# The opening of a graph-attention kernel reordered, and its last store moved to another queue

## The chip, the cores and the metric

The kernel runs on one core of a Trainium2 chip. The metric is the device time of one execution in microseconds. Before the change the median of three runs is 1751.27 us (1749.91 to 1752.59).

## What is computed

The inputs are x (2048 x 256), a sparse adj (2048 x 2048), and the weights Wq, Wk, Wv (256 x 2048, so 8 heads of 256) and Wout (2048 x 256). All are float32. The reference, cut:

```python
h = jnp.maximum(_layernorm(x, axis=-1), 0.0)
q = (h @ Wq).reshape(H, n, d)          # k and v likewise, H = 8, d = 256
a = jnp.einsum('hnd,hmd->hnm', q, k) * d ** -0.5
a = a + adj + adj
mask = adj == 0.0
a = jax.nn.softmax(jnp.where(mask, -1000000.0, a), axis=-1)
a = jnp.where(mask, 0.0, a)
out = jnp.einsum('hnm,hmd->hnd', a, v)
return x + out.transpose(1, 0, 2).reshape(n, H * d) @ Wout
```

## The kernel before

**Numbers.** Every float32 operand of a product is split into a high and a low float16 part, and three products (high-high, high-low, low-high) are added. ScalarE makes the high part, VectorE the low part. Before a weight is split it is scaled by a power of two that comes from the sum of its squares: ScalarE squares (`squares`, `wo_square`), TensorE adds over the partitions with a matmul against ones (`sum_squares`), and VectorE makes the scale in a chain of small instructions (`scale_of` for Wq, Wk, Wv, `wo_scale` for Wout).

**The opening (head 0).** Wq, Wk and Wv are loaded in four pieces each. TensorE projects Q in 8 units and K in 8 units (`project_first`), each a bank of 512 columns and 12 matmuls. Then come V and its product with this head's rows of Wout, called F here, in the order `VF` = V0, V1, F0, V2, F1, V3, F2, F3, two units each (`project_v`, `fold`). There are four banks (`work`). A bank is used again when VectorE has made the low part of the unit in it four units earlier (`units_first`, `units_v`; semaphore `bank_free`). F0 also waits for `wo_split`, which is given by VectorE's `wo_low(0)`.

**A head after that.** Its 2048 rows are 16 tiles of 128. For a tile, `scores` runs 24 matmuls into the four banks (two halves). On VectorE, `softmax_shift` adds the bias and takes the row maximum, half by half, and writes the shift. ScalarE does `exp` and `split_p` (the high part of the probabilities). GpSimd (head 0) or VectorE (later heads, `low_part`) makes the low part. SyncE transposes both parts by DMA (`turn_hi`, `turn_lo`), strictly in the order high, low, high, low. `apply` multiplies the transposed tile with V times Wout: 16 matmuls of 512 columns with the high part and 16 of 256 with the low part, mixed, or first all high ones and then all low ones when its argument `high_first` is set. VectorE adds the result to y (`update_y`). TensorE scores two tiles ahead of the one it applies: scores(2), apply(0), scores(3), apply(1), and so on. Tiles are counted from 0 here.

**The bias.** In head 0 the bias of each tile is made from adj. ScalarE scales it (`bias_part` in four parts for tile 0, `bias_tile` for the others), and VectorE makes the mask (`mask_tile`) and merges it (`bias_tile`). ScalarE issues the loads of adj (1 MB a tile, `load_raw`), and GpSimd stores the bias of every other tile in head 0 to memory (`store_bias`).

**What sets the order.** Each engine runs a list written out by hand at the end of its function; nothing is scheduled by a planner. Engines run their lists in order and wait on semaphores. The results leave through GpSimd, one DMA for each of the 16 tiles of y, in the last head.

Of the kernel before, what the change touches and what calls it, by code (L numbers as in the profile page):

```python
# [6 lines left out]
def preln_graph_attention(nc, x, adj, wq, wk, wv, wout, out):  # L7
# [4 lines left out]
    ds = bass.ds  # L12
# [3 lines left out]
    H = wq.shape[1] // D  # L16
    R = N // H
    KC = D // P
    T = N // P
# [31 lines left out]
    with ctx:  # L51
# [128 lines left out]
        out_stored = sem("out_stored")  # L180

# [18 lines left out]
        def _(sp):  # L200
# [57 lines left out]
            with sp.Fori(0, T // 2) as j:  # L258
                pair(H - 1, j)

        @block.gpsimd
        def _(pool):
# [93 lines left out]
            with pool.Fori(0, T // 2) as c:  # L356
                for u in range(2):
                    pool.wait_ge(y_free, T * (H - 1) + 2 * c + u + 3)
                    pool.sem_inc(pool_steps, 1)
                    pool.dma_start(out_t[ds(c, 1), u].rearrange("o r d -> (o r) d"),  # L360
                                   y[:, ds(2 * c + u, 1), :].rearrange("p o d -> p (o d)")).then_inc(out_stored, 16)
            pool.wait_ge(out_stored, 16 * T)
# [4 lines left out]
        def _(pe):  # L367
# [42 lines left out]
            def project_first():  # L410

                for w in range(2):
                    for s in range(CP):
                        pe.wait_ge(w_split[w], s + 1)
                        for dc in range(KC):
                            use = KC * (CP * w + s) + dc
                            pe.wait_ge(bank_free, use + 1)
                            project(use % 4, w, s, P * dc)
                        if s == (1, CP - 2)[w]:
                            pe.wait_ge(w_squared[w + 1], CP)  # L420
                            if w == 1:

                                pe.wait_ge(wo_squared, 1)
                            sum_squares(CP * (w + 1), CP + w).then_inc(w_summed[w + 1], 1)
# [67 lines left out]
            def head(h, last):  # L492
                if last:
                    pairs(h, 0, T // 2 - 1)
                else:
                    pairs(h, 0, T // 2 - 1)
# [11 lines left out]

            pe.wait_ge(const_set, 5)
# [8 lines left out]
            head(0, False)  # L518
# [5 lines left out]
        def _(act):  # L524
# [225 lines left out]
            squares(2, 3)  # L750
            wo_square(0)
            units_first(1, 1)
# [3 lines left out]
            units_first(1, 3)  # L756
            w_high(2, 2)
            units_v(0, VF[0:1])
            w_high(2, 3)
            units_v(0, VF[1:2])  # L760
            wo_high(0)
# [27 lines left out]
        def _(dve):  # L789
# [44 lines left out]
            def wo_scale(g):  # L834

                if isinstance(g, int) and g == 0:
                    dve.wait_ge(w_summed[2], 1)
                else:
                    dve.wait_ge(wo_summed, g)
# [50 lines left out]
            def units_first(w, s):  # L890
                dst = (qT, kT)[w]
                for dc in range(KC):
# [140 lines left out]
            def two_tiles(kind, h, i):  # L1033
                for u in range(2):
                    t = 2 * i + u
                    adj = kind == "first" and not (isinstance(t, int) and t == T - 3) or kind == "second" and u == 0
                    if kind == "first":
                        softmax_shift(kind, h, t + 2, i + 1, u)
                    else:
# [60 lines left out]
            units_first(1, 3)  # L1100
# [55 lines left out]
```

## Time and profile before

| | |
|---|---|
| median of three runs | 1751.27 us |
| the profiled execution, its own time | 1749.53 us |
| its span in the profile | 1747.7 us |
| TensorE busy | 96% of the span |
| VectorE busy | 65% |
| ScalarE busy | 47% |
| GpSimd busy | 8% |
| mean granted clock of TensorE | 0.994 |

The profiled execution's own time is 1.83 us above its span, and 1.74 us below the median of the runs. Busy shares are means over the span. The first 110 us differ from the rest: TensorE is busy 4.25 us of the first 20, and between 6.3 and 9.3 us of each 10 us from 40 to 110 us.

### The profile page before, as it was taken

What the parts mean: (1) busy time and instruction counts of PE and PEld (TensorE: products, weight loads), DVE (VectorE), ACT (ScalarE), POOL (GpSimd) and SP (SyncE); (2) the same over time, 40 slices, a digit from 0 to 9 for tenths busy, and PEclk for the clock granted to TensorE, in tenths of its full rate; (3) what the DMA queues carried; (4) which work ended last, traced back from release to release, by engine and by line L of the source; (5) the groups of instructions that cost most, each with busy time, mean ns of one, the idle gap of its engine ahead of it and who ended that gap; (6) DMA issues with size and microseconds to landing.
All of it is one profiled execution on the core that took longest, in us unless ns stands there. A gap on an engine that the chain in (4) does not pass through costs nothing.

```text
span 1747.7 us, 30308 instructions
## 1 busy us (share of the span) xinstructions
PE 1683.2 (96%) x10264; PEld 1007.0 (58%) x10264; DVE 1129.9 (65%) x2033; ACT 828.7 (47%) x864; POOL 131.2 (8%) x151
## 2 busy tenths in 40 slices
PE   5789999989999999999999999999999999999997
PEld 4545558545585556745576555765557555585554
DVE  5689976677756665566655766557665666655664
ACT  7577764466544434344344443344443444444332
POOL 0044440100001000010000100001000000000000
PEclk9899999999999999999999999999999999999999
DMA  7189983599926896288943888348982589817885
GB/s 253 55 218 251 240 216 103 145 237 251 245 53 172 202 208 153 54 206 203 215 110 86 211 208 215 73 120 213 214 209 57 141 206 208 199 48 178 215 208 120
DMA packets 568433, 302.28 MB, mean 173 GB/s; under 512 B 542912, under 2 KB 545472, under 8 KB 549952
## 3 DMA queue, kind: packets, MB, share of 16 engines
q1 hardware_dynamic: 546048, 147.10, 44.7%
q10 hardware_dynamic: 18144, 132.13, 20.9%
q0 software_dynamic: 4192, 22.55, 4.1%
q14 instruction: 36, 0.29, 0.0%
q8 instruction: 13, 0.21, 0.0%
HBM read 146.80 MB, written 18.87 MB: 95 GB/s over the span
## 4 chain that ended last, share of the span: by engine, by line
PE 74%; issue 7%; DMA 7%; DVE 5%; ACT 5%; POOL 1%; SPq 0%; DVEq 0%; ACTq 0%; POOLq 0%
PE yps L474 19%; PE yps L477 10%; PE work L464 9%; PE work L465 9%; PE work L463 9%; DMA pT<-p_sp 5%; PE work L393 4%; PE work L395 4%; PE work L394 4%; PE work L405 2%; PE work L407 2%; PE work L406 2%; DVE a L973 2%; ACT p_sp L610 1%; ACT bias L575 1%
## 5 line engine op out<-in xcount | busy, mean ns | idle before, releaser
L474 PE MATMUL yps<-vw,pT 128*128 128x512 f16 x2048 | 672.4, 380 | 21.4 <-DMA pT<-p_sp 21.4
L477 PE MATMUL yps<-vw,pT 128*128 128x256 f16 x2016 | 551.0, 273 | 0.0
L599 ACT ACTIVATE a<-a,shift,kappa 128x2048 f32<-128x2048 f32 x128 | 267.9, 2093 | 583.3 <-DVE shift L981 583.2
L973 DVE CUSTOM_DVE_ANT_0 a<-work,bias 128x1024 f32<-128x1024 f32 x256 | 311.6, 1221 | 175.1 <-PE work L465 147.3
L463 PE MATMUL work<-kT,qT 128*128 128x512 f16 x1024 | 388.2, 379 | 6.7 <-DVE half_max L973 6.7
L464 PE MATMUL work<-kT,qT 128*128 128x512 f16 x1024 | 388.1, 379 | 0.0
L465 PE MATMUL work<-kT,qT 128*128 128x512 f16 x1024 | 388.1, 379 | 0.0
L474 PEld LDWEIGHTS yps<-vw,pT 128*128 128x128 f16 x2048 | 201.3, 98 | 268.5 <-issue 29.9
L988 DVE TENSOR_TENSOR p_sp<-a,p_sp 128x2048 f16<-128x2048 f32 x112 | 256.2, 2287 | 28.0 <-ACT p_sp L610 28.0
L610 ACT ACTIVATE p_sp<-a 128x2048 f16<-128x2048 f32 x128 | 244.6, 1911 | 29.2 <-ACT mask_exp L601 16.5
L477 PEld LDWEIGHTS yps<-vw,pT 128*128 128x128 f16 x2016 | 197.7, 98 | 33.4
L1007 DVE SCALAR_TENSOR_TENSOR y<-yps,rdenom,y 128x256 f32 (+1 forms) x128 | 61.9, 484 | 209.8 <-PE yps L477 202.6
L463 PEld LDWEIGHTS work<-kT,qT 128*128 (+1 forms) x1024 | 100.2, 98 | 129.7 <-DVE half_max L973 7.0
L465 PEld LDWEIGHTS work<-kT,qT 128*128 (+1 forms) x1024 | 100.2, 98 | 120.8
L464 PEld LDWEIGHTS work<-kT,qT 128*128 (+1 forms) x1024 | 100.2, 98 | 107.2
L575 ACT ACTIVATE bias<-raw,s_bias 128x2048 f32<-128x2048 f32 x23 | 92.9, 4040 | 30.0 <-DMA raw<-in_adj_dram 14.9
L405 PE MATMUL work<-wo,vT 128*128 128x256 f16 x256 | 71.3, 279 | 8.8 <-DVE vw L887 5.2
L393 PE MATMUL work<-xT,wq_hi 128*128 128x256 f16 x256 | 71.0, 277 | 4.7 <-issue 3.9
L595 ACT ACTIVATE vT<-work 128x512 f16<-128x512 f32 x64 | 37.3, 594 | 80.3 <-PE work L395 80.3
L321 POOL TENSOR_TENSOR p_sp<-a,p_sp 128x2048 f16<-128x2048 f32 x16 | 68.0, 4248 | 67.1 <-ACT p_sp L610 67.0
L393 PE MATMUL work<-xT,wk_hi 128*128 128x256 f16 x256 | 70.5, 276 | 2.1 <-DVE kT L885 2.1
L407 PE MATMUL work<-wo,vT 128*128 128x256 f16 x256 | 71.4, 279 | 0.0
(114 smaller groups left out, 1731.1 us busy)
## 6 DMA issues: line engine op xcount, KB each, us to landing
bias<-bias_dram ACTq DMA_DIRECT2D x104, 1024.0 KB, 5.8
raw<-in_adj_dram ACTq DMA_DIRECT2D x22, 1024.0 KB, 5.3
bias_dram<-bias POOLq DMA_DIRECT2D x16, 1024.0 KB, 5.0
pT<-p_sp SPq DMA_TRANSPOSE x256, 4.5
vw<-in_L_gnn_Wq_dram SPq DMA_DIRECT2D x4, 512.0 KB, 7.2
a<-in_L_gnn_Wk_dram SPq DMA_DIRECT2D x4, 512.0 KB, 10.3
raw<-in_adj_dram SPq DMA_DIRECT2D x2, 1024.0 KB, 13.5
pT<-in_L_gnn_Wv_dram SPq DMA_DIRECT2D x4, 512.0 KB, 13.0
```

What stands on the lines that cost most here:

```text
L393: pe.matmul(o, hi, xT[:, 0, :, k, :], start=(k == 0), stop=False)
L407: last = pe.matmul(o, lo, wo[:, 0, k, :], start=False, stop=(k == KC - 1))
L463: pe.matmul(work[:, b, :], hi, kT[:, 0, k, cols], start=(k == 0), stop=False)
L464: pe.matmul(work[:, b, :], hi, kT[:, 1, k, cols], start=False, stop=False)
L465: last = pe.matmul(work[:, b, :], lo, kT[:, 0, k, cols], start=False, stop=(k == KC - 1))
L474: pe.matmul(yps[:, u, :], pT[:, u, 0, m, :], vw[:, m, :, :].rearrange("p s d -> p (s d)"), start=(m == 0), stop=False)
L477: last = pe.matmul(yps[:, u, D:2 * D], pT[:, u, 1, m, :], vw[:, m, 0, :], start=False, stop=(m == T - 1))
L575: act.activation(bias[:, u, :].rearrange("p (c r) -> p c r", c=H), raw[:, u, :].rearrange("p (r c) -> p c r", c=H), ACT.Copy, scale=s_bias ...
L599: act.activation(a[:, u, :], a[:, u, :], ACT.Exp, bias=shift[:, u:u + 1], scale=kappa[:, 0:1], accum_out=row_sum[:, u:u + 1])
L610: act.activation(p_hi, a[:, u, :], ACT.Copy).then_inc(p_hi_ready, 1)
L973: dve.tensor_tensor_reduce(a[:, u, cols], work[:, 2 * half:2 * half + 2, :].rearrange("p b n -> p (b n)"), bias[:, u, cols], 1.0, MASKED, ...
L988: dve.tensor_tensor(p_lo[u], a[:, u, :], p_hi, ALU.subtract).then_inc(p_split, 1)
```

## The change

The opening's lists on TensorE, ScalarE and VectorE are written in another order, one tile at the very end is treated otherwise, and the last of the 16 stores moves to SyncE. In parts:

1. The sum of squares for V is taken without Wout's. Wout's is a matmul of its own behind the last unit of K. ScalarE's `wo_square(0)` moves behind the high parts of K's piece 1.
2. `wo_scale(0)` on VectorE moves ahead of K's last unit. `wo_high(0)` and `wo_low(0)` move ahead of V's pieces 2 and 3.
3. VectorE takes the units of V and F in other groups: mask of tile 0 behind F0, bias of tile 0 behind V3.
4. `softmax_shift` of tile 0 moves ahead of VectorE's bias of tile 1.
5. TensorE's first `apply` runs with `high_first`. The first pair of tiles is written out for it.
6. In the last head, VectorE's low part of tile 14 moves from between the two halves of tile 15's maximum to behind its shift.
7. The store of y's last tile is issued by SyncE instead of GpSimd.

```diff
             # SyncE, at its end
+            sp.wait_ge(y_free, T * H + 2)
+            sp.dma_start(out_t[T // 2 - 1, 1], y[:, T - 1, :]).then_inc(last_stored, 16)
+            sp.wait_ge(last_stored, 16)
...
             # TensorE, project_first
                             project(use % 4, w, s, P * dc)
+                            if w == 1 and s == CP - 1 and dc == 1:
+                                pe.wait_ge(wscale_ready[2], 1)
+                                sum_wo(0)
                         if s == (1, CP - 2)[w]:
                             pe.wait_ge(w_squared[w + 1], CP)
-                            if w == 1:
-                                pe.wait_ge(wo_squared, 1)
-                            sum_squares(CP * (w + 1), CP + w).then_inc(w_summed[w + 1], 1)
+                            sum_squares(CP * (w + 1), CP).then_inc(w_summed[w + 1], 1)
...
+            def first_head():
+                scores(0, 2)
+                apply(0, 0, 0, True)
+                scores(0, 3)
+                apply(0, 0, 1)
+                head(0, False, 1)
...
             # ScalarE
+            units_first(1, 1)
             wo_square(0)
-            units_first(1, 1)
             units_first(1, 2)
             w_high(2, 0)
             w_high(2, 1)
             units_first(1, 3)
+            wo_high(0)
+            units_v(0, VF[0:1])
             w_high(2, 2)
-            units_v(0, VF[0:1])
+            units_v(0, VF[1:2])
             w_high(2, 3)
-            units_v(0, VF[1:2])
-            wo_high(0)
...
             # VectorE, two_tiles
+                    elif kind == "last" and isinstance(t, int) and t == T - 3:
+                        softmax_shift(kind, h, t + 2, i + 1, u)
+                        low_part(h, t + 1, i + u, 1 - u)
...
             # VectorE, the opening
             w_low(2, 1)
-            units_first(1, 3)
             dve.wait_ge(wscale_ready[2], 1)
             link(dve.reciprocal(out_unit[:, :], wscale[:, 2:3]))
             link(dve.tensor_scalar(out_unit[:, :], out_unit[:, :], P_SCALE / WO_TO, None, ALU.mult))
+            units_first(1, 3, range(0, KC - 1))
             wo_scale(0)
+            units_first(1, 3, range(KC - 1, KC))
+            units_v(0, VF[0:1])
+            wo_low(0)
             w_low(2, 2)
-            units_v(0, VF[0:2])
+            units_v(0, VF[1:2])
             w_low(2, 3)
-            wo_low(0)
+            units_v(0, VF[2:3])
             mask_tile(0, 0, 0)
-            units_v(0, VF[2:4])
+            units_v(0, VF[3:6])
             dve.wait_ge(scales_ready, 1)
             bias_tile(0, 0, 0)
-            units_v(0, VF[4:6])
+            units_v(0, VF[6:])
             mask_tile(0, 0, 1)
-            units_v(0, VF[6:])
+            softmax_shift("first", 0, 0, 0, 0)
             bias_tile(0, 0, 1)
-            softmax_shift("first", 0, 0, 0, 0)
             sum_up(0, 0, 0)
```

VectorE's list from the scale of Wout to tile 0's bias, before the change (`wo` is Wout's split, `wv_lo` V's weights, `vT` the units of V, `vw` those of F; x2 counts instructions):

```order
L857 TENSOR_SCALAR oscale<-oscale 128x1 [waits wo_steps]
L878 SCALAR_TENSOR_TENSOR wv_lo<-pT,wscale,wv_hi 128x1024 [waits w_hi_readyv]
L885 TENSOR_TENSOR vT<-work,vT 128x512 [waits unit_hi] x4
L878 SCALAR_TENSOR_TENSOR wv_lo<-pT,wscale,wv_hi 128x1024 [waits w_hi_readyv]
L861 SCALAR_TENSOR_TENSOR wo<-rows,oscale,wo 128x512 [waits wo_hi_ready]
L910 TENSOR_SCALAR mask,n_masked<-raw 128x2048 [waits raw_loaded0]
L887 SCALAR_TENSOR_TENSOR vw<-work,vw 128x2x256 [waits unit_hi] x2
L885 TENSOR_TENSOR vT<-work,vT 128x512 [waits unit_hi] x2
L922 SCALAR_TENSOR_TENSOR bias<-mask,bias 128x2048 [waits adj_scaled,mask_made,scales_ready]
```

The same place on VectorE in the changed kernel:

```order
L869 TENSOR_SCALAR oscale<-oscale 128x1 [waits wo_steps]
L897 TENSOR_TENSOR kT<-work,kT 128x512 [waits unit_hi]
L897 TENSOR_TENSOR vT<-work,vT 128x512 [waits unit_hi] x2
L873 SCALAR_TENSOR_TENSOR wo<-rows,oscale,wo 128x512 [waits wo_hi_ready]
L890 SCALAR_TENSOR_TENSOR wv_lo<-pT,wscale,wv_hi 128x1024 [waits w_hi_readyv]
L897 TENSOR_TENSOR vT<-work,vT 128x512 [waits unit_hi] x2
L890 SCALAR_TENSOR_TENSOR wv_lo<-pT,wscale,wv_hi 128x1024 [waits w_hi_readyv]
L899 SCALAR_TENSOR_TENSOR vw<-work,vw 128x2x256 [waits unit_hi] x2
L922 TENSOR_SCALAR mask,n_masked<-raw 128x2048 [waits raw_loaded0]
L897 TENSOR_TENSOR vT<-work,vT 128x512 [waits unit_hi] x2
L899 SCALAR_TENSOR_TENSOR vw<-work,vw 128x2x256 [waits unit_hi] x2
L897 TENSOR_TENSOR vT<-work,vT 128x512 [waits unit_hi] x2
```

Wout's low part stands two pieces of V earlier, and the instruction that follows these rows, tile 0's bias, comes behind the units of V2, F1 and V3 instead of ahead of F1.

VectorE's list from tile 1's mask to the end of tile 0's maximum, before the change:

```order
L910 TENSOR_SCALAR mask,n_masked<-raw 128x2048 [waits bias_made,raw_loaded1]
L887 SCALAR_TENSOR_TENSOR vw<-work,vw 128x2x256 [waits unit_hi] x4
L922 SCALAR_TENSOR_TENSOR bias<-mask,bias 128x2048 [waits adj_scaled,mask_made]
L928 TENSOR_SCALAR floor<-n_masked 128x1
L931 TENSOR_SCALAR floor<-floor 128x1 [waits floor_made]
L973 ISA a,half_max<-work,bias 128x1024 [waits floor_made,bank_filled,bias_made]
```

The same place on VectorE in the changed kernel:

```order
L899 SCALAR_TENSOR_TENSOR vw<-work,vw 128x2x256 [waits unit_hi] x4
L922 TENSOR_SCALAR mask,n_masked<-raw 128x2048 [waits bias_made,raw_loaded1]
L985 ISA a,half_max<-work,bias 128x1024 [waits floor_made,bank_filled,bias_made]
L985 ISA half_max 128x1
L985 ISA a,half_max<-work,bias 128x1024 [waits bank_filled]
L985 ISA half_max 128x1
L990 TENSOR_SCALAR row_max<-half_max,floor 128x1 [waits bank_free]
L993 TENSOR_SCALAR shift<-row_max,neg_kappa 128x1 [waits bias_used]
L934 SCALAR_TENSOR_TENSOR bias<-mask,bias 128x2048 [waits adj_scaled,mask_made]
```

Tile 0's maximum and shift now stand between tile 1's mask and tile 1's bias.

## Rows read from the trace of the kernel before

**Rows 1.** Waits of TensorE from 116 to 1700 us: total, times, longest.

```profile
PE yps L474 <- DMA pT<-p_sp: 16.1, 13, 2.9
```

**Rows 2.** Timeline, TensorE: start, length; in brackets the idle time before it.

```profile
40.49 0.36 PE L378 MATMUL sums<-wsq,ones 128*128 128x5 f32 x2 [0.70 <-ACT wo L543]
42.93 0.27 PE L393 MATMUL work<-xT,wk_hi 128*128 128x256 f16 x1 [2.08 <-DVE kT L885]
...
56.25 0.27 PE L405 MATMUL work<-wo,vT 128*128 128x256 f16 x1 [3.63 <-DVE wo L861]
...
73.72 0.28 PE L405 MATMUL work<-wo,vT 128*128 128x256 f16 x1 [5.17 <-DVE vw L887]
...
80.64 0.38 PE L463 MATMUL work<-kT,qT 128*128 128x512 f16 x1
...
104.28 0.38 PE L474 MATMUL yps<-vw,pT 128*128 128x512 f16 x1 [3.44 <-DMA pT<-p_sp]
...
116.49 0.38 PE L474 MATMUL yps<-vw,pT 128*128 128x512 f16 x1
```

**Rows 3.** Windows, TensorE: stretch, length, busy (matmuls), granted clock, DMA, GB/s.

```profile
56.90:60.30 3.40, 3.40 (x18) 0.51 0.00 0
60.30:63.70 3.40, 3.40 (x34) 1.00 0.00 0
```

**Rows 4.** Timeline, VectorE, opening.

```profile
49.47 0.16 DVE L841 TENSOR_SCALAR opow<-sums 128x1 f32<-128x1 f32 x1
...
50.62 1.27 DVE L878 SCALAR_TENSOR_TENSOR wv_lo<-pT,wscale,wv_hi 128x1024 f16<-128x1024 f32 x1
51.82 2.48 DVE L885 TENSOR_TENSOR vT<-work,vT 128x512 f16<-128x512 f32 x4
...
55.40 0.75 DVE L861 SCALAR_TENSOR_TENSOR wo<-rows,oscale,wo 128x512 f16<-128x512 f32 x1
...
70.46 2.29 DVE L922 SCALAR_TENSOR_TENSOR bias<-mask,bias 128x2048 f32<-128x2048 uint8 x1 [5.79 <-ACTq L768]
...
85.45 2.29 DVE L922 SCALAR_TENSOR_TENSOR bias<-mask,bias 128x2048 f32<-128x2048 uint8 x1 [3.29 <-ACT bias L575]
...
90.79 0.21 DVE L981 TENSOR_SCALAR shift<-row_max,neg_kappa 128x1 f32<-128x1 f32 x1
```

**Rows 5.** Timeline, ScalarE: tile 2's bias and tile 1's exponentials.

```profile
95.26 4.05 ACT L575 ACTIVATE bias<-raw,s_bias 128x2048 f32<-128x2048 f32 x1
99.21 2.08 ACT L599 ACTIVATE a<-a,shift,kappa 128x2048 f32<-128x2048 f32 x1
```

**Rows 6.** Timeline, SyncE: tile 1's two transposes, issue.

```profile
103.60 8.39 SPq L211 DMA_TRANSPOSE pT<-p_sp  x1
112.09 2.75 SPq L216 DMA_TRANSPOSE pT<-p_sp  x1
```

**Rows 7.** DMA issues, 103 to 104 and 112 to 113 us: us to landing.

```profile
pT<-p_sp SPq DMA_TRANSPOSE x1, 10.8
...
pT<-p_sp SPq DMA_TRANSPOSE x1, 4.3
```

**Rows 8.** Timeline of the last tile: VectorE's low part, TensorE's last score, second maximum.

```profile
1720.55 2.29 DVE L988 TENSOR_TENSOR p_sp<-a,p_sp 128x2048 f16<-128x2048 f32 x1
...
1721.43 0.38 PE L465 MATMUL work<-kT,qT 128*128 128x512 f16 x1
...
1722.75 1.22 DVE L973 CUSTOM_DVE_ANT_0 a<-work,bias 128x1024 f32<-128x1024 f32 x1
```

**Rows 9.** Chain that ended last, its end: start, length, what.

```profile
1726.97 1.92 ACT p_sp L610
...
1729.11 4.75 DMA pT<-p_sp
...
1739.99 0.49 DVE y L1010
...
1741.27 0.53 POOL out_dram L360
```

More of the change, by code:

```diff
@@ L180, in preln_graph_attention @@
         out_stored = sem("out_stored")
+        last_stored = sem("last_stored")
         VF = [("V", 0), ("V", 1), ("F", 0), ("V", 2), ("F", 1), ("V", 3), ("F", 2), ("F", 3)]
@@ L354, in _, with store_out @@
                 load_wo(g)
-            with pool.Fori(0, T // 2) as c:
-                for u in range(2):
[L358 to L362, printed above, removed]
+            def store_out(c, u):
+                pool.wait_ge(y_free, T * (H - 1) + 2 * c + u + 3)
+                pool.sem_inc(pool_steps, 1)
+                pool.dma_start(out_t[ds(c, 1), u].rearrange("o r d -> (o r) d"),
+                               y[:, ds(2 * c + u, 1), :].rearrange("p o d -> p (o d)")).then_inc(out_stored, 16)
+            with pool.Fori(0, T // 2 - 1) as c:
+                for u in range(2):
+                    store_out(c, u)
+            store_out(T // 2 - 1, 0)
+            pool.wait_ge(out_stored, 16 * (T - 1))
             for u in range(2):
@@ L490, in pairs, with head @@
                         apply(h, i, u)
[L492 to L496, printed above, removed]
+            def head(h, last, start=0):
+                pairs(h, start, T // 2 - 1)
+                if not last:
                     pe.wait_ge(xT_turned, 16 * h + 16)
@@ L517, in _ @@
             scores(0, 1)
-            head(0, False)
+            first_head()
             with pe.Fori(1, H - 1) as h:
@@ L834, in wo_scale @@
             def wo_scale(g):
[L836 to L839, printed above, removed]
+                dve.wait_ge(wo_summed, g + 1)
                 base = WO_STEPS * g
@@ L888, in unit, with units_first @@
                                              op1=ALU.subtract).then_inc(bank_free, 1)
-            def units_first(w, s):
+            def units_first(w, s, some=range(KC)):
                 dst = (qT, kT)[w]
-                for dc in range(KC):
+                for dc in some:
                     use = KC * (CP * w + s) + dc
```

## The prediction

> **What bounds the kernel now.** I read the waits of TensorE first, over the stretch behind the opening. From 116 to 1700 us it waits 16.1 us in 13 places for transposes [rows 1], about 1% of the stretch. So it is the bound there, and what starts earlier at 116 us ends earlier by as much. The timeline of TensorE in the opening comes second. Here it stands still: 2.08 us behind V's sum of squares (with 0.70 before that sum), 3.63 for Wout's low part ahead of F0, 5.17 for a low part of F1, 3.44 for tile 0's transpose [rows 2]. Third are the windows. Behind the stall at F0 the granted clock is 0.51 for 3.4 us, the level of 1.2 GHz, and 18 matmuls overlap that window; in the next one, at 1.00, it is 34 [rows 3]. One such stretch costs half its length, 1.7 us. At full clock a matmul of 256 columns takes 0.109 us (the counts take in those that overlap the edges), a pair of V or F with 24 of them 2.6 us. One of 512 columns takes twice that, so a tile's 24 scores take 5.2 us.
>
> The first place behind which TensorE no longer stops is 116.49, the apply of tile 1, and it starts there with no idle time ahead of it [rows 2]. Its data landed at 112.09 + 4.3 = 116.4 [rows 6, 7]. TensorE and tile 1's transposes arrive together, so the opening is worth only what the later of the two gains. I follow both.
>
> **V's sum.** Before, it waits 0.70 us for ScalarE's squares of Wout [rows 2]. Without them it waits for V's squares alone, and 0.1 remains: 0.6 us gained. K's next unit starts at 42.3 instead of 42.93. That stall is still about 2.5 us; I leave its half-clock stretch in place, which ends where it did. The new matmul for Wout's sum sits behind K's last unit; I take 0.5 us for it (0.36 long in its old form [rows 2], plus start-up; bounds 0 and 2, the latter if it had to wait like the old one). V1 ends on TensorE at 52.4, against 56.25 - 3.63 = 52.6.
>
> **F0.** From the start of Wout's scale chain to Wout's low part, VectorE takes 55.40 - 49.47 = 5.93 us: 1.15 for the chain, 1.20 for each of two V pieces, 0.60 for each of four units [rows 4]. In the changed list the chain is followed by one unit of K and two of V: 1.15 + 3 x 0.60 = 2.95. The chain starts at 49.47 - 0.6 - 0.6 (one K unit now stands behind it) = 48.3, so VectorE alone would reach Wout at 51.2. ScalarE is slower: it gets the scale at 49.5, makes Wout's high part, then V0's two high parts, so VectorE's V0 units are over at 52.0. F0 follows that instruction's start by 0.85, as 56.25 follows 55.40 [rows 2, 4]: 52.9. That is 3.4 us earlier with 0.5 us of idle time, and the half-clock stretch behind the old stall is gone, 1.7.
>
> **V2 to F3.** Before, F2 waits for F1's low part behind tile 0's bias merge, which itself stood 5.79 us waiting for ScalarE [rows 4]. Now F1 and V3 are served before that merge. TensorE runs from 52.9 through six pairs, 52.9 + 6 x 2.6 = 68.6. VectorE's pieces 2 and 3 are ready at 53.9 and 56.3, ahead of V2 (55.5) and V3 (60.7). ScalarE makes a quarter of tile 0's bias between pairs; with TensorE's pace the last quarter is ready at 65.1 instead of 70.3, the merge ends at 67.7, F2's units at 69.0. The scores of tile 0 start at 69.1 instead of 80.64: 11.5 us.
>
> **First maxima.** Before, tile 0's maximum waits behind tile 1's bias merge, which waited 3.29 us for ScalarE [rows 4]. Now it follows the scores, which end at 69.1 + 5.2 = 74.3. The shift comes 1.9 us later, at 76.2 instead of 90.79 + 0.21: 14.8 us. The moved merge, 2.3 us, is hidden: VectorE has until 79.5 before tile 1's second half is scored. ScalarE then makes tile 0's exponentials and split and tile 2's bias ahead of tile 1's exponentials [rows 5]. That queue starts from the shift, so 99.21 becomes 84.4.
>
> **Tile 1's transposes.** The high one is issued at 103.60 and takes 10.8 us, the low one at 112.09 and takes 4.3 [rows 6, 7]. The long one shares the DMA engines with a 1 MB load of adj and a 1 MB bias store; both are issued from the same queues of work, so they also move by 14.8 and meet it again. The low part lands at 116.4 - 14.8 = 101.6.
>
> **TensorE up to there.** Tile 1's scores 74.3 to 79.5, tile 2's 80.7 to 85.9 (a bank is free at 80.6). Tile 0's low transpose landed at 104.2 before, now at 89.4. With the high parts first, TensorE works from 85.9 to 89.4 on what it has and finishes at 91.2. Tile 3's scores end at 96.4. Then it waits 5.2 us for tile 1. That is longer than the 3.63 that was followed by a half clock [rows 2, 3], so I charge 1.7. High parts first thus buys nothing: TensorE is early anyway. Gain at the apply of tile 1: 14.8 - 1.7 = 13.1 us. Tiles 2 and 3 move with tile 1, and TensorE, now later against them than before, doesn't wait.
>
> **The end.** The second half of the last maximum starts at 1722.75 behind the low part of 2.29 us, though its scores are done at 1721.81 [rows 8]. Moving the low part away is worth at most 0.9 of its 2.2. In exchange tile 14's low transpose is issued 3 us later, at 1726.1, lands 4.3 later at 1730.4 [rows 7], and shares the engines with tile 15's high one, issued at 1728.3 instead of 1729.11 [rows 9]. Bounds: a gain of 0.9; or, if the second starts only when the first has landed and takes its 4.75, 1735.2 against 1733.9, a loss of 1.3. As the data of one moves while the other is set up, I take a gain of 0.6. The last store: GpSimd issues it 0.79 us after y is done (1740.48 to 1741.27), while SyncE issues 0.22 us after ScalarE (1728.89 to 1729.11) [rows 9]: 0.6. Its landing I take 0.3 shorter; bounds of the whole term 0 and 1.3. Together 0.9. The Trainium skill, "DMA: Bandwidth & Descriptors", Specifications, gives about 1 us to the first byte on GpSimd's path and 0.6 on SyncE's; by that the landing alone is 0.4 shorter and the term 1.0, an estimate, and no row here shows a 128 KB store from SyncE.
>
> **Sum.** 13.1 + 0.6 + 0.9 = 14.6 us. The profiled execution took 1749.53 (span 1747.7 and 1.83 around it) and would take 1734.9. The median of the runs is 1.74 above it: 1751.27 - 14.6 = 1736.7.
>
> **Rivals.**
> - *The clock holds.* The 5.2 us of idle time doesn't bring the half clock, or the one behind V's sum goes: 1.7 more, 1735.0. For it: that stall shrinks to 2.5 us. Against: the 5.2 us are longer than the stall at F0, which had it. 0.17.
> - *Tile 1's transpose isn't held up.* Without the 10.8 us it takes some 4.5, the low part is issued at 93.1 and lands at 97.4, TensorE waits only 1 us and keeps its clock. The apply of tile 1 is then 116.49 - 97.5 = 19.0 us earlier instead of 13.1: 1730.8. Against: the traffic that delays it comes from the same lists and moves with it. 0.08. The Trainium skill, "DMA: Bandwidth & Descriptors", Issuing engines are not separate DMA queues, says that DMAs of all issuers interleave on the same engines; by that rule the 10.8 us stay, and no idle queue helps.
> - *The opening gives less.* ScalarE, with Wout's high part at the head of its list, waits for the scale from 47.3 to 49.5, and V's high parts wait behind it. If the scale comes 2 us late (the new sum waiting, its upper bound), F0 starts at 54.9 with a half clock behind it: 3 us less, 1739.7. 0.2.
> - *The end loses.* The two last transposes follow one another: 1.9 worse than taken, 1738.6. 0.08.
> - *Slower.* Heads 0 to 2 meet the transposes worse. The 13 waits of 1.2 us each [rows 1] are too short for the half clock. If each grew past 3.4 us, it would cost 2.2 + 1.7 = 3.9 more; from four such waits on the gain is eaten, and with all 13 the time is 1787. For it: the waits are all for transposes, which share the engines with the bias traffic. Against: TensorE comes later to tile 1's data, so the slack grows. 0.02.
>
> **Numbers.** The forecast has 0.45: 1736.7. The range 1731 to 1741 holds the clock rival, most of the shorter opening and the losing end; it leaves out the unhindered transpose, the slower case and the tails of the others, 0.15 together. A measurement of this kernel tells about 0.2%, 3.5 us, from no change. Every case but the slower one lies more than 10 us below the kernel before. Faster 0.95, same 0.03 (several losses together), slower 0.02.
>
> **What would show it.** K's unit after V's sum at 42.3; F0 near 52.9 without a half clock; the first score near 69.1; tile 0's shift near 76.2, ahead of tile 1's merge; tile 1's low transpose landing near 101.6, with an idle TensorE from 96.4 and a clock of 0.5 behind it; as many waits after that as in [rows 1]. The forecast is wrong if TensorE's first score stays behind 73, if the transpose of tile 1 takes much more or less than 10.8 us, or if the gain at tile 1 is not found again at 1700 us.

## The result: 1743 us, faster, and short of the forecast by 6 us

The changed kernel took 1742.99 us (median of 5 runs, 1735.32 to 1745.86). The kernel before took 1752.59 on the same chip (5 runs, 1749.91 to 1753.06). The ratio is 0.9934, 95% interval 0.9905 to 0.9963. Run again it took 1742.04 (12 runs) beside 1755.54 (29 runs), ratio 0.992 [0.9894, 0.9945]. So the gain is 9.6 and 13.5 us by the medians, where 14.6 were forecast, and the time lies above the range of 1731 to 1741.

**The opening.** First the timeline of TensorE after the change, to be held against [rows 2].

```profile
38.77 0.39 PE L387 MATMUL sums<-wsq,ones 128*128 128x4 f32 x2
41.23 0.27 PE L402 MATMUL work<-xT,wk_hi 128*128 128x256 f16 x1 [2.08 <-DVE kT L897]
...
51.73 0.27 PE L414 MATMUL work<-wo,vT 128*128 128x256 f16 x1 [0.67 <-DVE wo L873]
...
68.16 0.39 PE L473 MATMUL work<-kT,qT 128*128 128x512 f16 x1 [0.55 <-DVE vw L899]
...
85.04 3.62 PE L484 MATMUL yps<-vw,pT 128*128 128x512 f16 x16
89.66 0.50 PE L492 MATMUL yps<-vw,pT 128*128 128x256 f16 x3 [1.01 <-DMA pT<-p_sp]
...
99.85 0.58 PE L484 MATMUL yps<-vw,pT 128*128 128x512 f16 x1 [3.08 <-DMA pT<-p_sp]
106.61 0.38 PE L473 MATMUL work<-kT,qT 128*128 128x512 f16 x1
```

The stalls of 3.63, 5.17 and 3.44 us are gone or down to about 1 us. V's sum no longer waits. The first score starts at 68.16 instead of 80.64. A new stall of 3.08 us stands at tile 1's apply, which starts at 99.85 instead of 116.49. About 1.0 us of each difference is no gain. On TensorE this run is 0.6 us ahead at 17 us and 1.0 us ahead from 26 to 38 us, before the first changed instruction of its list.

The windows of TensorE (columns as in [rows 3]) show full clock through V2 to F3. Behind the stall ahead of tile 1's apply, which starts at 99.85, the mean clock of a stretch is 0.62, and part of it is at the half clock. Also shown is a stretch in head 1, to which I come below.

```profile
51.70:59.70 8.00, 7.97 (x74) 1.00 0.00 0
59.70:67.70 8.00, 7.91 (x73) 1.00 0.01 2
100.00:104.00 4.00, 4.00 (x16) 0.62 0.95 297
428.00:432.00 4.00, 0.00 (x0) 0.50 1.06 124
432.00:436.00 4.00, 3.98 (x13) 0.50 1.02 195
```

VectorE's timeline answers to [rows 4]: tile 0's merge waits 0.57 us instead of 5.79, and the shift comes at 75.23 instead of 90.79, ahead of tile 1's merge.

```profile
50.89 0.74 DVE L873 SCALAR_TENSOR_TENSOR wo<-rows,oscale,wo 128x512 f16<-128x512 f32 x1
...
64.30 2.29 DVE L934 SCALAR_TENSOR_TENSOR bias<-mask,bias 128x2048 f32<-128x2048 uint8 x1 [0.57 <-ACTq L783]
75.23 0.22 DVE L993 TENSOR_SCALAR shift<-row_max,neg_kappa 128x1 f32<-128x1 f32 x1
75.36 2.28 DVE L934 SCALAR_TENSOR_TENSOR bias<-mask,bias 128x2048 f32<-128x2048 uint8 x1
```

Tile 1's exponentials on ScalarE start at 83.65 (99.21 in [rows 5]). SyncE issues its transposes then; against [rows 6] the high one, again among bulk transfers, takes 7.27 instead of 8.39:

```profile
88.05 7.27 SPq L212 DMA_TRANSPOSE pT<-p_sp  x1
95.43 2.69 SPq L217 DMA_TRANSPOSE pT<-p_sp  x1
```

**The rest.** The waits of TensorE from 100 to 1700 us answer to [rows 1]. One of the 14 is the stall of 3.1 us at tile 1. Without it there are 13, as many as before, but 24.0 us instead of 16.1, and the longest is 7.5 instead of 2.9.

```profile
PE yps L484 <- DMA pT<-p_sp: 27.1, 14, 7.5
```

The longest (timeline of TensorE) lies at the end of head 1, with the half clock shown above behind it:

```profile
432.02 0.58 PE L484 MATMUL yps<-vw,pT 128*128 128x512 f16 x1 [7.46 <-DMA pT<-p_sp]
```

A landmark that each head has once is the sum of squares of a weight. In head 1's (timeline of TensorE) the changed kernel leads by 16.0 us, the first row here against 276.25 before. In head 2's the lead has fallen to 5.0, 491.15 against 496.12, and in the last, 1540.83 against 1543.22, it is 2.4. Each of the three holds the head start of 1.0 us.

```profile
260.26 0.28 PE L387 MATMUL sums<-wsq,ones 128*128 128x1 f32 x2
...
491.15 0.28 PE L387 MATMUL sums<-wsq,ones 128*128 128x1 f32 x2
...
1540.83 0.28 PE L387 MATMUL sums<-wsq,ones 128*128 128x1 f32 x2
```

What is behind the wait is in the DMA issues (name, queue, count, KB each, median us to landing). Those of 410 to 430 us after the change:

```profile
raw<-in_adj_dram ACTq DMA_DIRECT2D x1, 1024.0 KB, 5.2
bias<-bias_dram ACTq DMA_DIRECT2D x1, 1024.0 KB, 14.3
bias_dram<-bias POOLq DMA_DIRECT2D x1, 1024.0 KB, 13.6
pT<-p_sp SPq DMA_TRANSPOSE x4, 9.5
xT<-x_sp SPq DMA_TRANSPOSE x1, 17.6
```

The same transfers before, 426 to 446 us, which is the same work 16 us later:

```profile
bias<-bias_dram ACTq DMA_DIRECT2D x1, 1024.0 KB, 7.4
bias_dram<-bias POOLq DMA_DIRECT2D x1, 1024.0 KB, 4.8
pT<-p_sp SPq DMA_TRANSPOSE x5, 5.5
xT<-x_sp SPq DMA_TRANSPOSE x1, 6.2
```

Nothing in the lists differs there; the load of adj and one transpose more are only a matter of where the stretches are cut. The distances are the same too. The store is issued 6.14 us behind the load of the bias before (439.84 and 433.70) and 6.05 after (423.95 and 417.90), the transpose ahead of the load 1.75 us before it in both. Yet after the change the load, the store and the three transposes issued from 416 to 426 us took 13.6 to 17.7 us each, up to three times as long as before. Why they did so here and not there, no row shows. I call it a jam below.

**The end.** The chain that ended last, and SyncE's timeline behind it, answer to [rows 9]. In the timeline, the first row is tile 14's low transpose and the next two are tile 15's:

```profile
1726.08 6.14 DMA pT<-p_sp
1732.36 3.61 PE yps L484 x16
```

```profile
1723.80 1.92 SPq L217 DMA_TRANSPOSE pT<-p_sp  x1
1726.08 2.20 SPq L212 DMA_TRANSPOSE pT<-p_sp  x1
1728.40 3.95 SPq L217 DMA_TRANSPOSE pT<-p_sp  x1
1738.86 0.38 SPq L263 DMA_DIRECT2D out_dram<-y  x1
```

Tile 15's high transpose takes 6.14 us where it took 4.75. The last update of y ends at 1738.82, SyncE issues the store 0.04 later, and the span ends at 1741.2: 2.4 us. Before, it was 1740.48 to 1747.7: 7.2 us.

Where the 7.2 us go, the DMA issues and the end of GpSimd's program show. The last store's time from issue to landing is 2.2 us from GpSimd and 1.9 from SyncE:

```profile
out_dram<-y POOLq DMA_DIRECT2D x1, 128.0 KB, 2.2
```

```profile
out_dram<-y SPq DMA_DIRECT2D x1, 128.0 KB, 1.9
```

The program ends on GpSimd with a DRAIN, an instruction behind its last wait (line 51 of the kernel, by source: ns of one, and its start). First before, then after:

```profile
L51 POOLq DRAIN  x1: 3822/3822/3822, 1743.7 to 1743.7; - x1
```

```profile
L51 POOLq DRAIN  x1: 3740/3740/3740, 1734.5 to 1734.5; - x1
```

Before, it starts when the last store has landed, and 3.8 of the 4.2 us between that landing and the end of the span are this instruction. After, GpSimd's own last DMA is tile 14's store. Its DRAIN runs from 1734.5 to 1738.25, beside the last apply, and ends 0.6 us ahead of y.

### The profile page after: what moved, and what is told of

Its sections match the earlier page's. It is cut to its first block, busy times and chain, and to the rows that moved or that the text cites. A ratio compares the mean times of both kernels' runs of the same rounds, so it can differ in the third digit from the quotient of the medians.

```text
span 1741.2 us, 30288 instructions
## 1 busy us (share of the span) xinstructions
PE 1682.9 (97%) x10266; PEld 1005.4 (58%) x10266; DVE 1128.9 (65%) x2033; ACT 828.6 (48%) x864; POOL 128.4 (7%) x150
## 4 chain that ended last, share of the span: by engine, by line
PE 75%; issue 7%; DMA 7%; DVE 5%; ACT 4%; SPq 1%; POOL 1%; DVEq 0%; ACTq 0%; POOLq 0%
PE yps L484 20%; PE yps L487 10%; PE work L475 9%; PE work L473 9%; PE work L474 9%; DMA pT<-p_sp 5%; PE work L402 5%; PE work L404 5%; PE work L403 5%; PE work L414 2%; PE work L416 2%; PE work L415 2%; DVE a L985 1%; ACT p_sp L625 1%; ACT a L614 1%
## 5 line engine op out<-in xcount | busy, mean ns | idle before, releaser
L484 PEld LDWEIGHTS yps<-vw,pT 128*128 128x128 f16 x2048 | 201.7, 99 | 278.2 <-issue 39.1
L590 ACT ACTIVATE bias<-raw,s_bias 128x2048 f32<-128x2048 f32 x23 | 92.9, 4039 | 30.2 <-DMA raw<-in_adj_dram 14.6
L402 PE MATMUL work<-xT,wq_hi 128*128 128x256 f16 x256 | 70.7, 276 | 4.7 <-issue 3.9
L403 PE MATMUL work<-xT,wq_hi 128*128 128x256 f16 x256 | 70.8, 276 | 0.0
L404 PE MATMUL work<-xT,wq_lo 128*128 128x256 f16 x256 | 70.7, 276 | 0.0
```

The source lines that it names most:

```text
L402: pe.matmul(o, hi, xT[:, 0, :, k, :], start=(k == 0), stop=False)
L403: pe.matmul(o, hi, xT[:, 1, :, k, :], start=False, stop=False)
L404: last = pe.matmul(o, lo, xT[:, 0, :, k, :], start=False, stop=(k == KC - 1))
L484: pe.matmul(yps[:, u, :], pT[:, u, 0, m, :], vw[:, m, :, :].rearrange("p s d -> p (s d)"), start=(m == 0), stop=False)
```

## Experiments

Three questions were open. What is each part worth? Is the lead lost to jams or was it never there? And what makes the jams? A comparison with before is always with runs of it on the same chip beside it; its own medians in these sets were 1755.54, 1751.47, 1753.47 and 1748.51 us, single runs 1743.33 to 1770.98.

**The changed kernel again, no edit**

> The changed kernel once more. Its five times were 1735.3, 1742.2, 1743.0, 1745.8 and 1745.9 us, and its profile lost 6.5 us of its lead in one wait of 7.46 us for a transpose at the end of head 1 (432 us), with half-clock stretches behind it. Theory J (the reordered opening brings a jam of the DMA queues in head 1, in most executions): again most times in 1741 to 1746, at most one or two near 1735, and the profile shows a transpose of over 13 us between 400 and 480 us. Theory C (a jam by chance, in any kernel, that happened to hit this one in four of five executions): times near 1735 in most executions now, and the kernel before shows some times 7 to 10 us above its usual 1751 in as many.

1742.04 us (1732.69 to 1750.40, 12 runs), against 1747.82 to 1765.19 for before. Runs of one kernel differ by 17 us. In this profile the lead is 14.2 us in head 1, 2.0 in head 2, and -3.3 in the last, with waits of 2.35 us at 418.71 and 10.59 at 471.04. The first loss comes in the same head as above; the place of the long wait is another one. The kernel before shows times up to 1765 as well, so the loss is not the changed kernel's alone, but only 4 of the 12 times are under 1740.

**Without the high-first apply (part 5)**

```diff
-            first_head()
+            head(0, False)
```

> The changed kernel, with the first apply mixed as before and its loop not written out. I charged high parts first with 1.7 us of half clock and no gain. By that, the apply of tile 1 starts with about 1 us of idle time and at full clock, but the half clock now follows the idle time ahead of tile 0's apply instead: lead at tile 4's scores within 0.5 us of the changed kernel's 15.2 us. Theory J has the jam in head 1 here too if it comes from when the opening ends (1741 to 1746 us); if it comes from the two tiles written out on TensorE, this kernel is free of it (1735 us).

1739.16 us (1735.95 to 1742.27, 6 runs), ratio 0.9916 [0.9885, 0.9947]. That isn't told apart from the changed kernel. The lead at tile 4's scores is 15.6 us (121.69 against 106.13), within the 0.5 expected. TensorE in its profile waits nowhere over 2.72 us from 120 to 1700 us, and the lead is 13.7 in head 2 and 10.9 in the last. Where no long wait comes, most of the lead stays.

**The opening alone (parts 6 and 7 undone)**

```diff
-            sp.wait_ge(y_free, T * H + 2)
-            sp.dma_start(out_t[T // 2 - 1, 1], y[:, T - 1, :]).then_inc(last_stored, 16)
-            sp.wait_ge(last_stored, 16)
...
-            pool.wait_ge(out_stored, 16 * (T - 1))
+            store_out(T // 2 - 1, 1)
+            pool.wait_ge(out_stored, 16 * T)
...
-                    elif kind == "last" and isinstance(t, int) and t == T - 3:
-
-                        softmax_shift(kind, h, t + 2, i + 1, u)
-                        low_part(h, t + 1, i + u, 1 - u)
```

> The reordered opening alone: last maximum and last store as before. The profile of the changed kernel has 2.4 us between the last update of y and the end of the span, the one before has 7.2. So this kernel should take 4.8 us more than the changed one for the store, and 0.5 us less for the last transposes, 4.3 together: near 1739.6 in an execution without the jam and 1746 to 1750 with it. My prediction's terms (0.9 and 0.6 of gain) would say 1.5 us more.

1745.10 us (12 runs), ratio 0.9941 [0.9916, 0.9966]. Its end is before's: the last transpose takes 4.71 us, and the span ends 7.05 us after y. Its lead shrinks as well, with the end untouched: 11.9 us in head 1, 6.9 in head 2, 2.8 in the last. The medians put it 3.1 us above the changed kernel, where the end by the profiles gives 4.3 and my forecast's terms 1.5.

**The end alone (parts 6 and 7, with the opening of before)**

```diff
+                    elif kind == "last" and isinstance(t, int) and t == T - 3:
+
+                        softmax_shift(kind, h, t + 2, i + 1, u)
+                        low_part(h, t + 1, i + u, 1 - u)
...
+            sp.dma_start(out_t[T // 2 - 1, 1], y[:, T - 1, :]).then_inc(last_stored, 16)
```

> The kernel before with only the end changed: low part of tile 14 behind tile 15's shift, last store by SyncE. By the profiles 4.8 - 0.5 = 4.3 us faster than before (about 1747.5), by my prediction's terms 1.5 us faster. Theory J: no jam in head 1, times as close together as those of the kernel before (within 3 us). Theory C: the jam shows as often as in the changed kernel.

1750.59 us (12 runs), ratio 0.997 [0.9947, 0.9994]. With the opening of before this profile still falls behind by 8.8 us up to head 2, for waits of 2.45 to 4.02: the run of before that I had read was a good one. The chain that ended last has the longer transpose again:

```profile
1739.58 5.93 DMA pT<-p_sp
1745.64 3.61 PE yps L483 x16
```

Two readings are free of jams, for they begin at the last tile. From the last update of y to the end of the span: 2.39 here, 2.32 to 2.46 in all ten profiles with SyncE's store, and 7.23, 7.05 and 7.20 with GpSimd's (5.93 in two later ones). The store is worth 3.5 to 4.9 us. From the last score to the last apply: 12.96 here, 13.17, 13.06 and 13.00 in the profiles of the changed kernel (two) and of r2, against 12.57 before and 12.53 with the opening alone. All seven profiles with the moved maximum have 12.96 to 13.33, the eight without it 12.53 to 12.62: it loses 0.4 to 0.8.

**Both kernels without the bulk of the bias traffic**

Stores and loads of the bias carry 128 of 2048 columns; the other columns of the bias are then wrong in later heads, and the work on them is the same. The edit, in either kernel:

```diff
-                pool.dma_start(bias_dram[ds(c, 1), u].rearrange("o p m -> (o p) m"),
-                               bias[:, u, :]).then_inc(bias_stored[u], 16)
+                pool.dma_start(bias_dram[ds(c, 1), u].rearrange("o p m -> (o p) m")[:, 0:P],
+                               bias[:, u, 0:P]).then_inc(bias_stored[u], 16)
...
-                act.dma_start(bias[:, u, :], bias_dram[ds(c, 1), u].rearrange("o p m -> (o p) m")
+                act.dma_start(bias[:, u, 0:P], bias_dram[ds(c, 1), u].rearrange("o p m -> (o p) m")[:, 0:P]
```

> The kernel before with the DMA of the made bias cut from 2048 to 128 columns, both the stores to memory and the loads back (later heads so work with a bias that is partly another tile's; the instructions are the same). Theory T (traffic): TensorE's long waits at the end of head 1, in every kernel, come from transposes that meet this traffic. Then the times lie within 3 us of each other instead of 17, and the median is near the fastest run of the kernel before or up to 15 us below. Theory O (other): the waits come from adj's loads, ScalarE or VectorE: the spread stays at 10 us or more and waits of over 3 us stay.

> The changed kernel with the same cut (stores and loads of the made bias, 128 of 2048 columns). By the profiles the change's terms are 15.2 (opening) + 4.8 (last store) - 0.6 (last maximum) = 19.4 us. Theory T: without the traffic nothing eats into that, this kernel is 18 to 20 us faster than the kernel before with the same cut. Rival K: the lead of the opening is partly lost in head 0 for another reason (VectorE's list has 92% in it), and the difference is 14 us or less.

Before: 1728.36 us (1727.76 to 1729.83). Changed: 1706.67 (1705.93 to 1707.04). The spread of 17 us has become 2.1 and 1.1, and the difference of the two is 21.7 us. Waits of TensorE from 120 to 1700 us, first before, then changed:

```profile
PE yps L474 <- DMA pT<-p_sp: 2.3, 2, 1.5
```

```profile
PE yps L484 <- DMA pT<-p_sp: 4.3, 3, 2.2
```

The lead is 18.5 us in head 1 and 18.5 in the last: 274.48 against 255.96, and 1525.2 against 1506.70 (timeline of the changed kernel):

```profile
255.96 0.28 PE L387 MATMUL sums<-wsq,ones 128*128 128x1 f32 x2
...
1506.70 0.28 PE L387 MATMUL sums<-wsq,ones 128*128 128x1 f32 x2
```

So the rule "what starts earlier ends earlier by as much" holds without the traffic, and it is the traffic that breaks it. It also shows the rival of the unhindered transpose: TensorE doesn't wait at tile 1's apply here, and the opening gives 17.9, for 0.6 us of the 18.5 are a head start ahead of the first changed instruction.

**Only the loads cut, the stores whole**

> The changed kernel with the stores of the made bias whole and only the loads back cut to 128 of 2048 columns. If the stores (heads 0 and 1 only, GpSimd's queue) are what jams, the spread stays near that of the changed kernel (10 us or more) and waits over 3 us show up to 490 us. If the loads are, it is as close together as the kernel with both cut.

1722.15 us (1717.73 to 1725.71, 5 runs). The spread is 8 us, and the longest wait 6.3 us, at 149.32, in head 0, ahead of the first load of the bias (issued at 229.87). The stores, with the loads of adj beside them, are enough for a jam. Nor are the loads innocent: without them the changed kernel is 18 to 21 us faster (by ratios or medians), and 15.5 more come off when the stores go too.

**The first apply mixed, and the last maximum as before; SyncE's store and the rest of the opening kept**

```diff
-            first_head()
+            head(0, False)
...
-                    elif kind == "last" and isinstance(t, int) and t == T - 3:
-
-                        softmax_shift(kind, h, t + 2, i + 1, u)
-                        low_part(h, t + 1, i + u, 1 - u)
```

> The parts that paid, together: reordered opening and last store by SyncE; the first apply mixed as before, the last maximum as before. By the profiles the last maximum's old order is worth 0.6 us and the mixed first apply between -1 and +2 us against the changed kernel: 0 to 2.5 us faster than the changed kernel's 1742, so 1739.5 to 1742 in the median, fastest runs near 1732. Both theories say the same here.

1737.64 us (1730.87 to 1746.24, 6 runs), ratio 0.9911 [0.9878, 0.9945]. Lower than the changed kernel, but not by more than the spread, and not on the same chip.

**The stores of the bias by another queue**

In r8's kernel and in before, the sixteen stores of 1 MB leave GpSimd's list and are issued by ScalarE:

```diff
-                store_bias(c + 1, 0, 2 * c + 3)
...
+            def store_bias(c, u, made):
+                act.wait_ge(bias_made, made)
+                act.dma_start(bias_dram[ds(c, 1), u].rearrange("o p m -> (o p) m"),
+                               bias[:, u, :]).then_inc(bias_stored[u], 16)
...
+                if kind == "first" and u == 0:
+                    store_bias(i + 1, 0, 2 * i + 3)
```

> The kernel of r8 (reordered opening with the first apply mixed, last maximum as before, last store by SyncE), whose sixteen 1 MB stores of the bias in heads 0 and 1 are issued by ScalarE's queue instead of GpSimd's; nothing is left out. Theory Q (GpSimd's queue is what disturbs: the same bytes from a hardware queue are no trouble for the transposes): the spread falls towards the 2 us of the kernels without the stores, no wait of TensorE over 3 us remains in heads 0 and 1, and the time is that of r8 less its loss, about 1722 us (r7, whose loads are cut, gave 1722.15; r6, with neither, 1706.67). Theory B (the bytes disturb, from whichever queue): the same as r8, 1737 us within 5, with a spread of 8 us or more. A third case: ScalarE's issue of the stores holds up its exponentials, some 1 us for each of sixteen stores, and the time rises to about 1750 us.

> The kernel before with only the stores of the bias moved from GpSimd's queue to ScalarE's. Theory Q: faster than before by the same as r9 is faster than r8, some 15 us: 1737 us with a spread of 2 to 3 us. Theory B: no change, 1751 us within 5, with a spread of 10 us. Its difference to r9 is what the opening and the last store give when the stores come from ScalarE: by the terms seen so far 13 (opening) plus 5 (store), 18 us.

1756.69 us (12 runs, ratio 1.0012 [0.9984, 1.0039]) for r8's kernel, 1778.38 (6 runs, 1.0115 [1.0074, 1.0157]) for before. Both are worse than with GpSimd's queue, by 19 and 25 us (r8 ran on another chip; by the ratios to before the 19 are 18), so it isn't GpSimd's queue as such. The median of r9 is nearest to the third case of its expectation, in which the stores hold ScalarE up. Its profile has something of it: from 120 to 440 us ScalarE's work on the next bias waits 39.1 us, in 6 places, for stores to land, against 11.2 in one place in r8. Which part of the loss that is and which the jams are, no run separates. The longest wait of TensorE in r11 is 13.74 us, at 452.37. DMA issues of 150 to 158 us in r9 show a store and two transposes jammed:

```profile
bias_dram<-bias ACTq DMA_DIRECT2D x1, 1024.0 KB, 15.7
pT<-p_sp SPq DMA_TRANSPOSE x2, 15.4
```

TensorE waits for them in head 0 (its timeline):

```profile
169.90 0.58 PE L472 MATMUL yps<-vw,pT 128*128 128x512 f16 x1 [6.22 <-DMA pT<-p_sp]
```

Next, the stores are issued by SyncE, each between two pairs of transposes, in r8's kernel (r10), in before (r12) and in the changed kernel (r13):

```diff
             def pair(h, j):
                 for u in range(2):
+                    if isinstance(h, int) and h == 0 and u == 1 and not (isinstance(j, int) and j == T // 2 - 1):
+                        store_bias(j + 1, 0, 2 * j + 3)
+                    if isinstance(h, int) and h == 1 and u == 0:
+                        store_bias(j, 1, T + j + 1)
```

> The kernel of r8, whose sixteen stores of the bias are issued by SyncE, in the queue that issues the transposes of the probabilities, each store between two pairs of transposes. Theory Q: as r9, about 1722 us. Theory B: as r8, 1737 us within 5. Theory S (a transpose that stands behind a 1 MB store in the same queue waits for it to end, some 5 us of traffic): TensorE waits at the pair behind each store, 16 times up to 5 us, 1745 to 1800 us.

> The kernel before with only the sixteen stores of the bias issued by SyncE between its transposes, as in r10. Theory O (what disturbs is that stores and transposes of two queues overlap; in one queue they are put one behind the other): faster than before by the 16 us by which r10 is faster than r8, about 1737 us, no wait of TensorE over 3 us between 130 and 1700 us. Rival (r10's gain comes from its own opening): no change, 1752 us.

> The changed kernel with only the sixteen stores of the bias issued by SyncE between its transposes. Its difference to r12 is what the change itself gives once the transposes do not meet GpSimd's stores. By the terms measured so far: opening 15.2 to 18.5, last store 4.8, last maximum -0.6, sum 19 to 23 us, so 1714 to 1718 us if r12 gives 1737. If the change were really worth only the 10 to 13 us of its own comparison with before, and not disturbed on its way, the difference would be 13 us or less. Against r10 (1720.24): the first apply of the high half, which was worth up to 5 us against the mixed one without the stores' and loads' bytes, and nothing with them.

| stores by SyncE in | us (runs) | ratio to before |
|---|---|---|
| r8's kernel (r10) | 1720.24 (1714.70 to 1729.97, 6) | 0.9807 [0.9764, 0.985] |
| before (r12) | 1735.70 (1732.10 to 1746.48, 10) | 0.993 [0.9905, 0.9956] |
| the changed kernel (r13) | 1719.97 (1715.99 to 1731.70, 6) | 0.9843 [0.9802, 0.9885] |

Both r10 and r13 beat both kernels of this study, with nothing left out. r10 met the 1722 of theory Q, though r9 had just refuted that theory, and r12 met the 1737 of theory O. Waits of TensorE from 120 to 1700 us in r12 and in r13:

```profile
PE yps L475 <- DMA pT<-p_sp: 7.9, 9, 1.5
```

```profile
PE yps L485 <- DMA pT<-p_sp: 8.7, 9, 1.5
```

No wait over 1.5 us is left, and the lead of r13 over r12 is 13.0 us in head 1 and 12.8 in the last: 271.31 against the first row here, 1530.51 against the second.

```profile
258.34 0.28 PE L388 MATMUL sums<-wsq,ones 128*128 128x1 f32 x2
...
1517.70 0.28 PE L388 MATMUL sums<-wsq,ones 128*128 128x1 f32 x2
```

A transpose behind a store in the same queue is held up only a little. SyncE's timeline in r13 has the store, and the transpose behind it, whose issue takes 4.80 us instead of the 3.39 of one without a store ahead. This edit changed two things, though: the queue, and the moment of the issue. In r8 the second store of head 1 is issued 68 us behind that head's sum of squares, in r10 51 us behind it. No run moved the one without the other.

```profile
141.29 3.39 SPq L212 DMA_TRANSPOSE pT<-p_sp  x1
...
151.86 0.34 SPq L221 DMA_DIRECT2D bias_dram<-bias  x1
152.45 4.80 SPq L212 DMA_TRANSPOSE pT<-p_sp  x1
```

My expectation of 19 to 23 us for r12 less r13 was too high: it is 15.7 by medians. It took 15.2 for the lead at tile 4 from the first pair of profiles; it is 15.1 there (121.69 against 106.61), of which 1.0 is the head start. In r12 and r13, which have no head start to each other, it is 13.2 at tile 4 (119.82 against 106.64) and 13.0 in head 1, as in the prediction. The store gives 3.6 here (5.93 to 2.36) instead of 4.8, for GpSimd's DRAIN is 2.52 us long where it no longer issues the bias stores. Between the last landmark and the last apply (1721.30 against 1708.97) another 0.5 is lost, the transposes' 4.77 against 6.05 less what the earlier maximum gives.

## Why the forecast fell short, step by step

- **V's sum and F0: right.** K's unit was forecast for 42.3 and came at 41.23, F0 for 52.9 and came at 51.73, with 0.67 us of idle time for 0.5. Less the 1.0 by which the run was ahead, they are 0.1 and 0.2 earlier than said.
- **V2 to F3, first maxima: right.** First score 69.1 forecast, 68.16 measured. Shift 76.2 forecast, 75.23 measured. Less the 1.0 again, both are met within 0.1. The chain of work on VectorE and ScalarE sets the pace as described.
- **Tile 1's transposes: right in kind.** The traffic moved with the lists and held the high one up again, 7.27 us of issue for 8.39. TensorE stood 3.08 us, not 5.2, and the half clock came behind it. The gain by tile 4's scores was 15.1 us, 14.1 without the head start, and 13.2 in r13 against r12, for the 13.1 forecast. The rival with the unhindered transpose needs the bias traffic gone (17.9 us).
- **High parts first buys nothing: right.** 1742.04 with and 1739.16 without; 1719.97 with and 1720.24 without, where the stores go by SyncE (there the last maximum differs too).
- **The last maximum: wrong sign.** I took a gain of 0.6 inside bounds of +0.9 and -1.3. It loses 0.4 to 0.8. The second transpose, issued at 1726.08, only 2.3 us behind tile 14's, takes 5.9 to 6.1 us instead of 4.7. "The data of one moves while the other is set up" was the failed step. The first landed at 1728.28, the second 3.9 us later, close to the losing bound, in which one follows the other. The term by itself was small, and the rival of the losing end had named it.
- **The last store: the term was mis-sized, for a part of it was missing.** 0.9 with an upper bound of 1.3; measured 3.5 to 4.9. The two parts that I had are right: from update to issue 0.75 us are saved (0.79 to 0.04) for the 0.6 taken, and the landing is 0.3 shorter (2.2 to 1.9), as taken. What I had at nothing is GpSimd's DRAIN, which before stands behind the landing of the last store and after runs beside the last apply: 3.8 us, and 2.5 in r12. The page of before would have warned me: span 1747.7 less the 1741.27 of [rows 9] is 6.4 us for a store that lands after 2.2. I didn't subtract.
- **"What starts earlier at 116 us ends earlier by as much": this failed.** The terms as measured add up to 14.1 + 4.8 - 0.6 = 18.3 us, and 9.6 to 13.5 arrived. In the profile most of it is lost in head 1, where SyncE's transposes meet the 1 MB stores and loads of the bias, and 2.6 us more from head 2 on (5.4 in r1), where only the loads are left. Whether they jam differs from run to run, at the same distances of issue in the place shown above, and one jam costs TensorE 3 to 11 us in these profiles, in the one shown above with a half clock behind it. The kernel before has it too: without the traffic it is 23 us faster and its spread is 2 us. Two experiments bear the cause out: cut the traffic and the difference is 21.7 us, where the terms give 17.9 + 4.8 - 0.6 = 22.1; keep it, but in order with the transposes, and it is 15.7, where they give 13.0 + 3.6 - 0.5 = 16.1.
- **The rival "slower" had this mechanism and too little of its weight.** I let all 13 waits grow a little, or nothing. What happens is that one or two grow by 5 to 10 us, which takes a quarter to a half of the gain without turning its sign. That case was missing between the forecast and the slow one. The prediction also called the 13 waits too short for the half clock. That is so of their mean of 1.2 us, but behind the longest, which ends at 366.37, the clock of before was already 0.50 from 368 to 370 us.
- **The range.** Three runs of before within 2.7 us (1749.91 to 1752.59) hid a spread of 17 us or more. My range of 10 us had no term for it.

Not settled: whether the changed kernel really loses more to jams than before does, 5 to 9 us by the medians. The intervals of the two sets reach from a gain of 6.5 to one of 18.6 us, so part of the shortfall may be chance, and part this one schedule; no run varied its timing alone. Nor is it settled whether the queue of the stores or the moment of their issue helps in r10, r12 and r13. Nor is the spread of 15 us that r10 and r13 still have explained: two of six runs of each took 1726 to 1732, and no profile is of one of those. The loads of the bias, still in ScalarE's queue, weren't moved.

## What to carry to other kernels

Where a fine-grained DMA (here a transpose that feeds the bound engine) and bulk transfers run from different queues, a lead won upstream isn't safe: look at the longest landing of each kind, not the median, and give the range a term for a jam. Try to put the bulk transfers into the queue of the critical ones, between them; that brought 13 us in the kernel before and 14 to 23 in the changed ones, by ratios or medians. And subtract the last landing from the end of the span. What is left over is the end of the engine that waited for it. Here it was 4.2 us on GpSimd and 0.4 on SyncE, and the last store was a cheap thing to move.

## What the runs showed of the hardware

- **The same transfer, several durations.** A transpose of the probabilities took 4.3 us alone [rows 7], 10.8 beside a load and a store [rows 7], 15.7 (issued at 416.15) in a jam; a 1 MB store 4.8 or 13.6. The bias traffic costs 23 us in before and 32 to 36 in the changed kernel (by ratios or by medians), though TensorE never waits for a store or load of it by itself. The Trainium skill, "DMA: Bandwidth & Descriptors", Issuing engines are not separate DMA queues, says that all issuers' DMAs interleave on the same engines. The slowdown agrees with that rule; the rule alone doesn't tell that the queue and the moment of the issue matter as much as they do here.
- **Queue and moment of the bulk stores.** 1 MB stores by ScalarE, GpSimd and SyncE gave 1756.69, 1737.64 and 1720.24 us for one and the same kernel otherwise. From 120 to 440 us a store took 8.2, 5.0 and 4.8 us in the median. SyncE's keep their order with the transposes. The moments of issue differ too, and why ScalarE's are worse than GpSimd's no run tells.
- **The last store.** 128 KB from GpSimd's queue took 5.1 to 6.4 us from issue to the end of the span, from SyncE's 2.3. By the Trainium skill, same page, Specifications, the two paths differ by about 0.4 us to the first byte, an estimate from its 1 and 0.6. The landings, 2.2 and 1.9 us after the issue, agree with that.
- **GpSimd's end.** The rest is GpSimd's DRAIN behind its last landed DMA: 3.74 to 3.82 us in the ten profiles where it issues the bias stores, 2.44 to 2.52 in the five where it doesn't. In r5 and r6, whose stores are as many but a sixteenth of the size, it is as long as in the others of their group. SyncE's took 0.01 us behind the last store. That the DRAIN grows with the DMAs that GpSimd has issued is my reading of these two groups; no run varied their number alone.
- **Two transposes in flight.** The second, issued 2.3 us behind the first, landed after 5.9 to 6.1 us instead of the 4.7 of one issued 6.2 us behind.
